# Routing tokens to experts: scatter by group as the gates are known, in place of a list of places and gathers

### What is the reference?

```python
gate = softmax(flat_x @ w_gate.T)
topk_scores, topk_idx = top_k(gate, 2)
cw = (one_hot(topk_idx, 8) * topk_scores[..., None]).sum(axis=1)
h = gelu(einsum('td,edh->teh', flat_x, W1) + b1)
y = einsum('teh,ehd->ted', h, W2) + b2
out = einsum('ted,te->td', y, cw)
```

### What does the change do?

- Each expert gets a region of 4096 rows in DRAM (`pairs`, 32768 rows of 129 numbers). The regions are filled with zeros during `mixing_basis`, 16 transfers on ScalarE's queue.
- The gate is computed per group of 4 blocks, inside the loop of `retention` and of `combine_first`. As soon as a group's places are known, GpSimd scatters its token rows, two for each token, into the regions; column 129 of a row holds the number of the token's pair.
- `retention` is unrolled, keeps its residual in place in `x1T`, turns x1 into rows itself and takes its inverse roots on GpSimd by a power. `routing` is gone; a table of 39 tiles (owner, where, how many places valid) is made once at the end (`tile_tables`).
- The tiles load their rows with plain transfers from a place in the regions. Results are scattered from the tile by GpSimd, to the row of the pair, so that the mixing loads whole blocks and weighs them in wide operations.
- `field_basis` runs at the end of `combine_first`; the second experts' weights are loaded during `moe_first`.

```diff
-def routing(nc, w, c, dram, stage):
-def fetch_tokens(nc, pool, rows, c, xg, gathered, turned, ring):
-def fetch_results(nc, pool, rows, c, yg, gathered, mixed, ring):
...
+def gate_count(nc, pe, g, w, n, out):
+    pe.wait_ge(g["picked"], n + 1)
+    if n >= 1:
+        pe.wait_ge(g["placed"], n)
+    by_pair = g["kept"][:].rearrange("p e b -> p (e b)")
+    nc.tensor.matmul(out[:, 0:NE * GB], w["ones"][:], by_pair, start=True, stop=True)
+    nc.tensor.matmul(out[:, NE * GB:2 * NE * GB], w["below"][:], by_pair, start=True, stop=True).then_inc(g["counted"], 1)
+
+
+def gate_place(nc, dve, ch, g, c, n, counts):
...
+    dve.wait_ge(g["counted"], n + 1)
+    ch.link(nc.vector.tensor_tensor_scan(flat(g["upto"][:]), flat(g["goes_on"][:]), total, 0.0, ALU.mult, ALU.add))
...
+    if n >= PR:
+        dve.wait_ge(g["scattered"][n % PR], 2 * GB * 16 * (n // PR))
+    nc.vector.tensor_scalar(g["index"][:, n % PR, :, :], place, -1.0, None, ALU.add).then_inc(g["placed"], 1)
+
+
+def scatter(nc, pool, g, dram, n, b):
+    if b == 0:
+        pool.wait_ge(g["rows_kept"], n + 1)
+        pool.wait_ge(g["placed"], n + 1)
+    for k in range(2):
+        nc.gpsimd.indirect_dma_start(dram["pairs"], bass.IndirectOffsetOnAxis(ap=g["index"][:, n % PR, k, b:b + 1], axis=0),
+                                     g["pairs"][:, n % PR, b, k, :], None).then_inc(g["scattered"][n % PR], 16)
...
 def mixing_basis
+                for k in range(FILLS):
+                    act.dma_start(dram["pairs"].rearrange("(k p n) r -> k p (n r)", k=FILLS, p=128)[k, :, :], c["none"][:]).then_inc(c["filled"], 16)
...
 def retention: GpSimd
+                for u in range(GROUPS + 3):
+                    n, r, q = u - 1, u - 2, u - 3
+                    if 0 <= r < GROUPS and u <= GROUPS:
+                        gate_root(r)
+                    if u < GROUPS:
+                        mask(u, 0)
+                        mask(u, 1)
+                    if 0 <= n < GROUPS:
+                        norm_root(n)
+                    if u > GROUPS and 0 <= r < GROUPS:
+                        gate_root(r)
+                    if q == 0:
+                        pool.wait_ge(c["filled"], 16 * FILLS)
+                    for b in range(GB):
+                        if 0 <= q < GROUPS:
+                            scatter(nc, pool, g, dram, q, b)
+                        if u < GROUPS and b in (1, 3):
+                            mask(u, 2 + b // 2)
+                all_scattered(pool, g)
 def retention: VectorE
+                for u in range(GROUPS + 2):
+                    n, half = u - 1, u % 2
...
+                    if 0 <= n - 1 and u <= GROUPS:
+                        gate_norm(n - 1)
...
+                    if 0 <= n - 1:
+                        gate_pick(nc, dve, ch, g, c, n - 1)
+                    if u < GROUPS:
                         decay(u, 2)
...
+                    if 0 <= n - 1:
+                        dve.wait_ge(gate_seen, n + 1)
+                        gate_place(nc, dve, ch, g, c, n - 1, seen[:, 64:64 + 2 * GB * NE])
+                    if u + 1 < GROUPS:
                         keep_qk(u + 1, 1 - half)
...
+                tile_tables(nc, ch, g, w, c)
...
+def load_pairs(sp, t, xg, ring, gathered, turned, aimed, c, dram):
+    if t >= ring:
+        sp.wait_ge(turned, t - ring + 1)
+        sp.wait_ge(aimed, t - ring + 1)
+    where = sp.value_load(c["where"][0:1, t:t + 1], min_val=0, max_val=NE * CAP // SLOTS - 1)
+    sp.dma_start(xg[:, t % ring, :, :], dram["pairs"].rearrange("(t j p) r -> t p j r", j=2, p=128)[bass.ds(where, 1), :, :, :].squeeze(0)
+                 ).then_inc(gathered[t % ring], 16)
+
+
+def store_results(nc, pool, t, y, aim, AR, YS, y_kept, aimed, stored, results):
+    pool.wait_ge(y_kept, t + 1)
+    pool.wait_ge(aimed, t + 1)
+    for j in range(2):
+        nc.gpsimd.indirect_dma_start(results, bass.IndirectOffsetOnAxis(ap=aim[:, t % AR, j:j + 1], axis=0),
+                                     y[:, t % YS, j, :], None).then_inc(stored[t % YS], 16)
...
 def combine_first: VectorE
+                for u in range(GROUPS):
+                    if u + 1 < GROUPS:
+                        weigh(nc, dve, u + 1, yt, YR, loaded, weighed, c)
+                    shift(u)
+                    if u + 1 < GROUPS:
+                        mix(u + 1)
+                    gate_pick(nc, dve, ch, g, c, u)
+                    gate_place(nc, dve, ch, g, c, u, count_ps)
+                tile_tables(nc, ch, g, w, c)
+                field_vector(dve)
...
 def combine_second: VectorE
+                for u in range(GROUPS):
+                    weigh(nc, dve, u, yt, YR, loaded, weighed, c)
+                    mix(u)
+                    if u >= 1:
+                        residual(u - 1)
                 residual(GROUPS - 1)
```

More of the change, by code:

```diff
@@ L64, in over_experts, with router, of_group, gate_prime @@
     return ap.unsqueeze(2).to_broadcast([128, ap.shape[1], NE])
+CAP = B * T
+SLOTS = 256
+TILES = 2 * B * T // SLOTS + NE - 1
+ROW = D + 1
+PR = 3
+FILLS = 16
+PACKED = 1156
+def router(m):
+    g = {"lg": m.sb("gate_logits", [128, GB, NE]), "p": m.sb("gate_weights", [128, GB, 2 * NE]), "mx": m.sb("gate_max", [128, GB]),
+         "t8": m.sb("gate_top", [128, GB, 8]), "pad": m.sb("gate_pad", [128, 1]), "rest": m.sb("gate_rest", [128, GB, 2 * NE]),
+         "kept": m.sb("kept", [128, NE, GB]), "goes_on": m.sb("goes_on", [128, NE, GB]), "upto": m.sb("upto", [128, NE, GB]),
+         "behind": m.sb("behind", [128, NE]), "index": m.sb("index", [128, PR, 2, GB], U32),
+         "pairs": m.sb("pairs", [128, PR, GB, 2, ROW]),
+         "cnt": m.sb("cnt", [128, NE]), "over": m.sb("over", [128, NE, 16]), "tiles": m.sb("tiles", [128, NE]),
+         "ends": m.sb("ends", [128, NE]), "first": m.sb("first", [128, NE]), "off": m.sb("off", [128, NE]), "full": m.sb("full", [128, NE]),
+         "off_step": m.sb("off_step", [128, NE]), "full_step": m.sb("full_step", [128, NE]),
+         "ended": m.sb("ended", [128, TILES, NE]), "by_off": m.sb("by_off", [128, TILES, NE]), "by_full": m.sb("by_full", [128, TILES, NE]),
+         "owner": m.sb("owner", [128, TILES]), "where": m.sb("where", [128, TILES]), "left": m.sb("left", [128, TILES])}
+    for s in ("logits", "shifted", "exp", "picked", "counted", "placed", "rows_kept"):
+        g[s] = m.sem("gate_" + s)
+    g["scattered"] = [m.sem(f"scattered{i}") for i in range(PR)]
+    return g
+def of_group(n):
+    return slice(n * GB, (n + 1) * GB)
+def gate_prime(nc, ch, g, w):
+    nc.vector.memset(g["p"][:], -1.0)
+    ch.link(nc.vector.memset(g["goes_on"][:], 1.0))
+    nc.vector.memset(g["goes_on"][:, :, 0], 0.0)
+    ch.link(nc.vector.tensor_copy(g["behind"][:], w["region"][:]))
 def gate_shift(nc, ch, g):
@@ L82, in gate_pick @@
     ch.link(nc.vector.tensor_tensor(p, p, over_experts(g["mx"][:]), ALU.mult))
-    nc.vector.memset(g["carry"][:], 0.0)
-    for b in range(g["rows"]):
+    nc.vector.memset(g["pad"][:], 0.0)
+    for b in range(GB):
         last = nc.vector.max(g["t8"][:, b, :], g["p"][:, b, :])
@@ L88, in gate_pick @@
     ch.link(nc.vector.memset(g["t8"][:, :, 2:8], -1.0))
-    nc.vector.memset(g["carry"][:], 0.0)
-    for b in range(g["rows"]):
-        last = nc.vector.match_replace(g["rest"][:, b, :], g["t8"][:, b, :], g["p"][:, b, :], 0.0)
+    nc.vector.memset(g["pad"][:], 0.0)
+    for b in range(GB):
+        last = nc.vector.match_replace(g["rest"][:, b, :], g["t8"][:, b, :], g["p"][:, b, :], 2.0)
     ch.link(last)
-    nc.vector.tensor_tensor(g["cw"][:].rearrange("p e b -> p b e"), p, g["rest"][:, :, 0:NE], ALU.subtract).then_inc(g["picked"], 1)
@@ L96, in gate_memory @@
[L96 to L107, removed]
+    nc.vector.tensor_scalar(kept, g["rest"][:, :, 0:NE], 1.5, None, ALU.is_ge).then_inc(g["picked"], 1)
@@ new lines, in scatter, with all_scattered @@
+def scatter(nc, pool, g, dram, n, b):
[5 more added lines that the diff above has]
+                                     g["pairs"][:, n % PR, b, k, :], None).then_inc(g["scattered"][n % PR], 16)
+def all_scattered(pool, g):
+    for i in range(PR):
+        pool.wait_ge(g["scattered"][i], 2 * GB * 16 * len(range(i, GROUPS, PR)))
@@ L113, in mixing_basis @@
+def mixing_basis(nc, w, c, dram, start_loads):
     K, R = 32, 64
@@ L285, in _ @@
             def _(sp):
[L286 to L312, removed]
+                for u in range(GROUPS):
+                    sp.dma_start(xT[:, u, :], dram["xT"][u, :, :]).then_inc(x_in[u], 16)
@@ L314, in _ @@
+                landed(sp)
             @block.gpsimd
             def _(pool):
[L316 to L324, removed]
+                ch = Chain(pool, pool_chain)
@@ L465, in _ @@
                 keep_v(0, 0)
-                with act.Fori(0, TURNS) as it:
-                    for half in range(2):
-                        u = it * 2 + half
+                for u in range(GROUPS + 2):
+                    n, half = u - 1, u % 2
+                    if u < GROUPS:
```

(221 more changed lines are left out.)

669 lines of the change are left out of this document (280 added, 389 removed).

### What did one profiled run look like?

How to read it: one execution, slowest core, us unless ns; L and a number is a source line. 1 busy time by engine, 2 the same in 40 slices (tenths; PEclk the granted TensorE clock), 3 DMA queues, 4 the chain that set the end, 5 groups by cost and what they waited for, 6 DMA issues and landing times. The chain is left out here.

```text
span 2454.3 us, 38981 instructions
## 1 busy us (share of the span) xinstructions
PE 1860.3 (76%) x12399; PEld 1335.2 (54%) x12399; DVE 1313.4 (54%) x3383; ACT 1055.0 (43%) x3096; POOL 782.8 (32%) x985
## 2 busy tenths in 40 slices
PE   2268876895158971499986789999999998776886
PEld 1134445795157960266655567667676766554332
DVE  5545448342263433577765556655655664332774
ACT  0023321342003430388863456656656665554343
POOL 0012110653705537133341660523415052200322
PEclk9988775898558985599987899999999999888888
DMA  6011002232302222200002212121221212100200
GB/s 225 0 44 39 26 26 69 64 72 55 81 1 53 71 64 78 71 27 26 26 26 61 79 44 71 32 57 36 67 48 40 68 35 47 27 8 15 88 0 34
DMA packets 162081, 122.78 MB, mean 50 GB/s; under 512 B 86933, under 2 KB 135254, under 8 KB 161686
## 3 DMA queue, kind: packets, MB, share of 16 engines
q1 hardware_dynamic: 152854, 102.34, 14.4%
q0 software_dynamic: 9088, 18.63, 3.4%
HBM read 82.13 MB, written 38.78 MB: 49 GB/s over the span
## 5 line engine op out<-in xcount | busy, mean ns | idle before, releaser
L765 POOL DMA_INDIRECT moe_xg<-rows,c_token x156 | 162.5, 1042 | 262.6 <-POOLq L50 151.8
L2315 DVE TENSOR_TENSOR delta_sv<-delta_sv,delta_zp 32x256 f32<-32x256 f32 x384 | 161.3, 420 | 154.3 <-PE delta_zp L2069 147.9
L1601 ACT ACTIVATE field_p<-field_sp,field_nm 128x128 f32<-128x128 f32 x512 | 179.9, 411 | 8.7 <-DVE field_nm L1685 8.7
L2069 PE MATMUL delta_zp<-delta_sv,delta_ct 128*32 128x128 f32 x1536 | 128.5, 289 | 60.5 <-DVE delta_sv L2315 59.4
L2245 POOL TENSOR_TENSOR delta_dd<-delta_ll,delta_minus 128x1024 f32<-128x1024 f32 x8 | 22.5, 2812 | 464.4 <-DMA delta_ll<-lanes 464.4
L2037 PE MATMUL delta_xp<-delta_la,delta_di 128*128 128x256 f32 x512 | 129.2, 399 | 28.7 <-DMA delta_di<-inverses 22.7
L775 POOL DMA_INDIRECT mix_yg<-y,c_place x128 | 121.0, 945 | 90.3 <-issue 38.4
L323 POOL TENSOR_TENSOR ret_pT<-ret_pT,w_causal 128x512 f32<-128x512 f32 x32 | 40.6, 1268 | 310.3 <-ACT ret_pT L437 310.3
L2069 PEld LDWEIGHTS delta_zp<-delta_sv,delta_ct 128*32 128x32 f32 x1536 | 72.8, 112 | 118.3 <-DVE delta_sv L2315 85.2
L2252 POOL TENSOR_TENSOR delta_dd<-delta_dd,delta_prod 128x30 f32<-128x30 f32 (+14 forms) x240 | 129.0, 537 | 18.8
L2250 POOL TENSOR_TENSOR delta_prod<-delta_ll,delta_dd 128x30 f32<-128x30 f32 (+14 forms) x240 | 127.9, 533 | 18.8
(11 more groups left out here) (494 smaller groups left out, 4787.6 us busy)
## 6 DMA issues: line engine op xcount, KB each, us to landing
delta_al<-alpha SPq DMA_DIRECT2D x33, 512.0 KB
y<-moe_y SPq DMA_DIRECT2D x78, 128.0 KB
w_E<-in_E_dram SPq DMA_DIRECT2D x2, 4624.0 KB, 19.1
lanes<-delta_la SPq DMA_DIRECT2D x128, 32.0 KB
delta_ll<-lanes SPq DMA_DIRECT2D x8, 512.0 KB
inverses<-delta_dd SPq DMA_DIRECT2D x8, 512.0 KB, 5.3
delta_di<-inverses SPq DMA_DIRECT2D x32, 128.0 KB, 3.4
x1T<-ret_x1T SPq DMA_DIRECT2D x11, 256.0 KB
```

Source lines behind the costliest of these rows:

```text
L765: nc.gpsimd.indirect_dma_start(xg[:, t % ring, j * D:(j + 1) * D], None, rows, bass.IndirectOffsetOnAxis(ap=c["token"][:, 2 * t + j:2 * t ...
L1601: last = nc.scalar.activation(p[:, slot, h, :], s_ps[i][:, k, :], ACT.Exp, bias=nm[:, slot, h:h + 1], accum_out=zs[:, slot, h:h + 1])
L2069: last = nc.tensor.matmul(z_ps[h // HH][g * BL:(g + 1) * BL, h % HH, :], ct[:, h, g * BL:(g + 1) * BL], sv[:, h, :], start=True, stop=True)
L2315: nc.vector.tensor_tensor(sv[rows, two, :], sv[rows, two, :], z_ps[2 * pair // HH][rows, at, :], ALU.subtract).then_inc(s["z_kept"], 1)
```

### What were the times without the change?

| | before |
|---|---|
| time, median of 3 | 2460.61 us |
| the profiled execution's time | 2456.11 us |
| its span | 2454.3 us |
| TensorE busy | 1860.3 us (76%) |
| VectorE busy | 1313.4 us (54%) |
| ScalarE busy | 1055.0 us (43%) |
| GpSimd busy | 782.8 us (32%) |
| mean granted TensorE clock | 0.868 of full |
| GpSimd gathers of tokens (156) | 162.5 us |
| GpSimd gathers of results (128) | 121.0 us |

### Faster or slower?

New time over old: 0.9502, so faster.

The changed kernel takes 2338.9 us (median of 8 runs, 2333.24 to 2345.22) against 2460.65 us before: a ratio of 0.9502, 95% interval 0.9482 to 0.9521. Its profiled execution has a span of 2336.8 us, 117.5 us under that of before.

What follows compares the result with a forecast made beforehand. Between the first layer's attention and the field attention, single engines working alone, stage after stage, were taken to set the end. Savings of 31 + 46 + 48 + 12 less 24 us gave 113 us, so 2348 us, range 2300 to 2395.

Steps and rivals of the forecast that it cites:

- The second mixing saves 48 us: Second mixing: 90 us of gathers becomes block loads and three wide operations a group, about 42 us; 48 us saved.
- The first mixing with gate and list saves 46 us: First mixing, gate and second list: 156 us becomes eight groups of about 10.5 us, 110 us with lead and last scatter.
- Of the list after the attention 31 us go, 20 us are lost in its loop and 4 us to clearing the regions: First attention: some 31 of the list's 46 us go; gating charged 2.5 us for each of eight groups, clearing 4 us.
- The tile stages lose 4 us at their ends and gain as much at their start: Expert tile stages: 4 us lost at their ends, as much gained at their start.
- The field stage hides, 12 us saved: Small field stage, before alone behind the second mixing: hidden by the change, 12 us saved.
- The fear that the gating would stretch each attention group by 18 us and hold TensorE to half clock: Attention loop: gating's waits stretch each group by 18 us, giving about 2475 us; chance of ending slower 0.04.

### Why was the prediction right, and where its terms were off?

The kernel became 121.8 us faster, 2460.65 to 2338.9 us. The main cause is that GpSimd's gathers of results no longer hold the mixings by themselves and that the gate and the places are worked out beside other work. The largest part is shown by undoing it: with the results of the second experts stored plainly and gathered again, the second mixing took 87.9 us instead of 28.0 and the kernel 2391.32 us, a ratio of 0.9701 to before in place of 0.9502: some 49 of the 122 us were lost again (0.0199 of 2460.65).

The rest hangs on the new scatters of token rows running beside the gates. With them held back until the last gate, the same 128 scatters with the same number of instructions on every engine, the kernel took 2449.66 us, a ratio of 0.9935 to before in place of 0.9502. This is not what the kernel before had lost on token rows: there they were gathered inside the tile stages, beside TensorE. The scatters are new work in the attention and the first mixing, and the run shows what they would cost if nothing ran beside them. That the two lists and the first mixing's gathers had held up their stages (17.8 and 32.2 us) is read from the stages of the two traces; no run put them back.

So the saving is not in a cheaper transfer, since a scatter keeps GpSimd at least as long as a gather of results did (0.977 to 1.133 us against 0.945 us), but in what runs beside it.

The forecast of 2348 us rested on a sum of terms, and each can be read from the stages of the two traces.

- **The second mixing saves 48 us** was the mechanism right and the size too small: 59.4 us (87.4 to 28.0). The forecast's 42 us gave each of eight groups about 5 us for loads and three wide operations; the groups follow one another every 2.5 to 2.7 us. VectorE is busy 20.28 of 28.0 us and waits 3.8 us for loads, 3.4 of them for the first, so the loads of 512 KB keep up with it.
- **The first mixing with gate and list saves 46 us** was too much: 32.2 us (153.5 to 121.3). The forecast gave eight groups 84 us (10.5 us each) and the whole 110 us. With the token scatters held back the eight gates took 77.3 us, so their chain had not been sized too small; beside the scatters they took 97.8 us, as VectorE paused between its own linked operations, up to 4.9 us at once and 24.9 us over the stage, and waited 4.7 us for a free row buffer. These 29.6 us, which the sum did not have, are the whole difference in when VectorE was through with the stage (119.4 and 89.8 us after its start).
- **Of the list after the attention 31 us go, 20 us are lost in its loop and 4 us to clearing the regions**: the stage is 17.8 us shorter, where the terms give 7. Clearing cost 0.5 us at the first barrier. From GpSimd's first mask to the end of its last the loop grew by 11.1 us (201.6 to 212.6), not by 20; from there to the first experts 27 us went, not 31. A turn with a gate grew by more than the 2.5 us charged, from 26.4 to 30.2 us in the mean of five, but the first turn fell from 27.6 to 18.0 us. The loop's length is known to some microseconds only: two other kernels with the same attention code took 207.3 and 214.2 us.
- **The tile stages lose 4 us at their ends and gain as much at their start**: they lose 19 us at their ends. VectorE's wait behind the last tile went from 2.9 to 12.57 and 12.12 us. 6.4 us of each is GpSimd's drain, which begins only when the last scatter has landed; with plain stores in the second experts that wait was 2.99 us again. Starts and tiles gave about 12 us back, so that the two stages are 4.4 and 2.0 us longer.
- **The field stage hides, 12 us saved**: 13.2 us left the end, but it ends the first mixing: its store lands 5.7 us after GpSimd's drain. Taken out of the mixing, it shortened that by 4.0 us and took 10.0 us alone, so that some 6 of the 12 us were saved; the whole time, up by 10.6 us, does not tell 6 from 12.

The fear that the gating would stretch each attention group by 18 us and hold TensorE to half clock did not come true. A group took 28.9 to 31.9 us in the turns with a gate, against 24.6 to 27.6 us in the kernel before, and TensorE's granted clock over the loop went from 0.79 to 0.75, between its two levels. In the first mixing the mean is 0.50, the 1.2 GHz level.

The errors went both ways, 11 us on the second mixing and 11 us on the attention against 14 us on the first mixing and 6 us on the tile stages. The mechanism was forecast rightly, but that the total came within 9 us is luck in part: errors larger than that nearly cancelled.

### What carries over to other kernels?

Ask of an indirect transfer not what it costs but what runs beside it: scattering as soon as a group's places are known hid most of 128 transfers, and with the same transfers held back to the end of the gating 107 of the 122 us were lost again (0.0433 of 2460.65). Moving the scattering to the side that has idle time (here GpSimd in the tiles, 158.8 us of waiting) lets the next stage read whole blocks with wide operations. But an indirect transfer that is the last thing in a stage puts GpSimd's drain on the path, 5.3 to 6.4 us at three stage ends here; look for it in the idle time behind the stage, not in busy time.

### What did the runs show of the hardware that was not expected?

- GpSimd's drain at a stage's end took 5.3 us (attention, first mixing) or 6.4 us (tile stages) after its last indirect transfer had landed, and 0.03 us in the second experts when that stage had none. In the first mixing it ended 5.7 us before the field stage's store landed and held nothing up. The last scatter of the first experts landed 2.2 us after its issue. The Trainium skill's page "DMA: Bandwidth & Descriptors", section "Anatomy of one DMA — SWDGE (gpsimd) path", gives about 2.0 us of fixed time for a transfer that GpSimd issues; the trace agrees with 2.2 us, and the drain comes on top of it.
- Beside a long row of scatters VectorE's linked operations were released late. The trace shows it in the first mixing of the changed kernel:

```profile
643.97 0.16 DVE L135 MATCH_REPLACE8 mix_gate_rest<-mix_gate_top,mix_gate_weights 128x16 f32<-128x16 f32 x1
649.03 0.20 DVE L137 TENSOR_SCALAR mix_kept<-mix_gate_rest 128x32 f32<-128x32 f32 x1 [4.90 <-remote]
```

  The second operation waits only for the first, which ended at 644.13; VectorE's own semaphore, which that end raises, is on record as raised at 649.00. The same gates ran without one such pause when the scatters were held back. None stands in the attention either, nor in the first 12 us of scatters behind held-back gates (715.6 to 728), so scatters alone are not enough for it; what delays the release stays open.
- In the tile stages the first of a tile's two scatters, issued just before VectorE copies weights, took 1.36 us in most tiles, the second 0.96 us:

```profile
426.62 1.36 POOL L783 DMA_INDIRECT y<-moe_y,moe_aim  x1 [23.12 <-DVE moe_y L930]
...
427.10 0.76 DVE L911 COPY moe_wt<-w_E 128x1156 f32 x1 [0.76 <-DVE moe_y L930]
...
428.29 0.96 POOL L783 DMA_INDIRECT y<-moe_y,moe_aim  x1 [0.30 <-issue]
```

  The Trainium skill's page "SBUF — State Buffer", section "SBUF: two separate sides", says that GpSimd cannot write a transfer's descriptors while VectorE copies float32 within SBUF. The direction agrees, with 0.40 us here. Of the 156 scatters 67 took over 1.04 us; each of them overlapped such a copy, and 65 ended 0.12 us after the copy's end, while the 87 scatters beside no copy all took less. That the copy is the cause was not tried by a run without it.
